# Every third probability residue moved from GpSimd to VectorE in a fused decoder layer

**Profile.** How to read it: one execution, slowest core, us unless ns; L and a number is a source line. 1 busy time by engine, 2 the same in 40 slices (tenths; PEclk the granted TensorE clock), 3 DMA queues, 4 the chain that set the end, 5 groups by cost and what they waited for, 6 DMA issues and landing times.

```text
span 406.6 us, 5800 instructions
## 1 busy us (share of the span) xinstructions
PE 338.4 (83%) x2037; PEld 265.0 (65%) x2037; DVE 234.2 (58%) x458; ACT 204.4 (50%) x328; POOL 282.3 (69%) x225
## 2 busy tenths in 40 slices
PE   0369658799988847467799898998999999999995
PEld 0247446456665635455588677886888888888883
DVE  4786687766577576655555474544543544444433
ACT  2226422389876978521665444735454454445331
POOL 3363276968878979493488786749896877986830
PEclk9999998999996969559699999999999999999999
DMA  7400000026000000000852674364664665466101
GB/s 230 155 1 0 2 0 1 6 65 172 2 6 2 6 0 2 0 2 22 235 168 67 174 195 133 95 162 115 191 172 130 177 193 166 122 164 202 61 0 52
DMA packets 53053, 37.05 MB, mean 91 GB/s; under 512 B 36025, under 2 KB 46689, under 8 KB 53025
## 3 DMA queue, kind: packets, MB, share of 16 engines
q1 hardware_dynamic: 52528, 35.93, 31.8%
q10 hardware_dynamic: 496, 0.76, 0.6%
HBM read 35.36 MB, written 1.18 MB: 90 GB/s over the span
## 4 chain that ended last, share of the span: by engine, by line
PE 65%; DVE 13%; ACT 8%; POOL 6%; issue 3%; DMA 2%; SPq 1%; POOLq 0%; DVEq 0%; ACTq 0%
PE ps L444 50%; POOL ptl L656 2%; PE ps L938 2%; DMA wraw<-in_L_attn_Wo 2%; PE ps L886 2%; ACT pt L766 2%; DVE pl L1200 2%; PE ps L942 2%; PE ps L1100 2%; DVE hl L543 2%; PE ps L959 2%; DVE mx L1331 2%; PE ps L887 2%; PE ps L962 1%; DVE stats L1133 1%
## 5 line engine op out<-in xcount | busy, mean ns | idle before, releaser
L343 POOL TENSOR_TENSOR gl<-wstage,gh 128x768 fp32r<-128x768 f32 x48 | 88.7, 1851 | 20.5 <-ACT gh L428 20.5
L356 POOL TENSOR_TENSOR tg<-sg,wb 128x512 f32<-128x512 f32 x48 | 70.1, 1461 | 26.9 <-ACT sg L414 25.1
L543 DVE TENSOR_TENSOR hl<-hf,hh 128x512 fp32r<-128x512 f32 x48 | 53.3, 1111 | 42.4 <-ACT hh L418 42.4
L444 PE MATMUL ps<-zth,gh 128*128 128x512 f32 x192 | 77.1, 402 | 0.7 <-ACT sg L414 0.7
L444 PE MATMUL ps<-ztl,gh 128*128 128x512 f32 x192 | 75.9, 395 | 0.0
L444 PE MATMUL ps<-zth,gl 128*128 128x512 f32 x192 | 75.9, 395 | 0.0
L539 DVE TENSOR_TENSOR hf<-ps,tg 128x512 f32<-128x512 f32 x48 | 33.1, 691 | 56.9 <-POOL tg L356 56.8
L418 ACT ACTIVATE hh<-hf 128x512 fp32r<-128x512 f32 x48 | 30.2, 630 | 70.3 <-DVE hf L539 70.3
L656 POOL TENSOR_TENSOR ptl<-pt,pth 128x768 f16<-128x768 f32 x32 | 52.8, 1653 | 11.1 <-ACT pth L772 10.8
L428 ACT ACTIVATE gh<-wstage 128x768 fp32r<-128x768 f32 x48 | 39.9, 839 | 21.3 <-PE ps L444 11.8
L444 PEld LDWEIGHTS ps<-zth,gh 128*128 128x128 f32 x192 | 37.0, 193 | 8.9 <-ACT sg L414 1.1
(11 more groups left out here) (154 smaller groups left out, 636.3 us busy)
## 6 DMA issues: line engine op xcount, KB each, us to landing
wstage<-in_L_ffn_w_gate SPq DMA_DIRECT2D x32, 192.0 KB, 3.8
wstage<-in_L_ffn_w_up SPq DMA_DIRECT2D x32, 192.0 KB, 4.3
wstage<-in_L_ffn_w_down SPq DMA_DIRECT2D x16, 384.0 KB, 5.0
wb<-routing_t SPq DMA_DIRECT2D x32, 192.0 KB, 3.0
wb<-routing_t SPq DMA_DIRECT2D x32, 128.0 KB, 2.9
wb<-routing_t SPq DMA_DIRECT2D x32, 64.0 KB, 2.7
xs<-in_x SPq DMA_DIRECT2D x4, 256.0 KB, 7.8
cw<-in_ctx SPq DMA_DIRECT2D x1, 1024.0 KB, 9.9
```

The lines of the kernel that those rows point to most:

```text
L343: pool.tensor_tensor(gl[:, r % 2, part], wstage[:, r % 2, part], gh[:, r % 2, part].bitcast(F32), ALU.subtract).then_inc(g["glo"], 1)
L356: pool.tensor_tensor(tg[:, q % 2], sg[:, q % 2], wb[:, r % 2, c], ALU.mult).then_inc(g["tmul"], 1)
L444: mm = pe.matmul(dst, a, b, start=first and k == 0 and j == 0, stop=last and k == n - 1 and j == 2, skip_group_check=True)
L543: dve.tensor_tensor(hl[:, q % 3], hf[:, q % 2], hh[:, q % 3].bitcast(F32), ALU.subtract).then_inc(g["hlo"], 1)
```

**Old kernel.**

| what | value |
|---|---|
| time, median of 3 runs | 408.4 us (408.3 to 410.16) |
| the profiled execution | 408.42 us, span 406.6 us |
| busy over the span | PE 83%, POOL 69%, DVE 58%, ACT 50% |
| residues on POOL (L656) | 32, from 84.4 to 164.1 us |
| busy of 20 us, 80 to 100 us | PE 18.72, ACT 16.30, POOL 14.78, DVE 12.76 |
| 100 to 120 us | PE 18.56, ACT 16.09, POOL 16.04, DVE 13.84 |
| 120 to 140 us | PE 17.60, ACT 15.28, POOL 18.13, DVE 13.79 |
| 140 to 160 us | PE 12.74, ACT 15.07, POOL 17.74, DVE 11.66 |
| granted PE clock in these four | 1.00, 1.00, 0.83, 0.83 |

**Reference program.**

```python
# x: 4 batches x 256 tokens x 256; 16 heads of 16
scores = jnp.einsum('bhqd,bhkd->bhqk', Q, K) / jnp.sqrt(jnp.float32(D_HEAD))
scores = jnp.where(causal, scores, jnp.float32(-jnp.inf))
A = jax.nn.softmax(scores, axis=-1)
AV = jnp.einsum('bhqk,bhkd->bhqd', A, V)
...
x = x + attention(layernorm(x))
x = x + cross(layernorm(x), ctx_2048)     # fp8-rounded 256 x 256 product for each batch
x = x + ffn(layernorm(x))                 # 32 experts, the 8 best of each token
```

**Change tried.** Pairs 2, 5, 8, ... 29 (10 of 32) have their residue taken by DVE, with a semaphore of its own. POOL did the residue of pair m in step m + 11; DVE does it at the end of step m + 12, behind the row maxima and the chain work of that step. The exponential and the product with the values wait for whichever engine has the pair.

```diff
+        def residue_done(eng, m):
+
+            if m % 3 == 2:
+                eng.wait_ge(g["pl16v"], (m + 1) // 3)
+            else:
+                eng.wait_ge(g["pl16"], m + 1 - (m + 1) // 3)
...
                 m = step - LAG
-                if 0 <= m < NB * NPAIR:
+                if 0 <= m < NB * NPAIR and m % 3 != 2:
                     pool.wait_ge(g["ph16"], m + 1)
                     pool.tensor_tensor(ptl[m % 3][:, :], pt[:, m % 2], pth[m % 3][:, :], ALU.subtract
                                        ).then_inc(g["pl16"], 1)
...
                     if m >= 2:
-                        act.wait_ge(g["pl16"], m - 1)
+                        residue_done(act, m - 2)
...
                 pe.wait_ge(g["ph16"], m + 1)
-                pe.wait_ge(g["pl16"], m + 1)
+                residue_done(pe, m)
...
                 chain(step)
+                m = step - LAG - 1
+                if 0 <= m < NB * NPAIR and m % 3 == 2:
+                    dve.wait_ge(g["ph16"], m + 1)
+                    dve.tensor_tensor(ptl[m % 3][:, :], pt[:, m % 2], pth[m % 3][:, :], ALU.subtract
+                                      ).then_inc(g["pl16v"], 1)
```

More of the change, by code:

```diff
@@ L228, in decoder_layer @@
         names = ("ah al ambs amxs atp av_ready avt_n bias_x cab car cen cev cs1 cs2 cs3 cs4 csb csc csf ctr ctp down e_ready "
-                 "exs fin ftp gate ghi glo hhi hlo hmul lg lmxs mng mnl mtp osums pff ph16 phh pj pl16 pll qam qev "
+                 "exs fin ftp gate ghi glo hhi hlo hmul lg lmxs mng mnl mtp osums pff ph16 phh pj pl16 pl16v pll qam qev "
                  "qs1 qs2 qs3 qs4 qsb qsc qsf qtp reps rev rev2 rin rp rtp rwt s_max s_ready silu t_ready tmul "
```

**Outcome.** Run time went up by 0.97%.

The changed kernel takes 413.58 us (median of 6 runs, 412.71 to 415.36); the kernel before, timed again beside it, takes 410.31 us (median of 6, 408.3 to 411.34). The ratio over all these runs is 1.0097, 95% interval 1.0061 to 1.0133: slower, by about 4 us. (The two medians alone lie 3.3 us, or 0.8%, apart.) The profiled executions are not typical ones: that of before (408.42 us) is near the fastest of its kind, that of after (415.36 us) the slowest of its own.

The account below looks back on a forecast made before the run. No single engine was taken to bound the attention steps; PE, ACT and DVE hand work round. Sum: 3.3 - 1.5 - 0.5 = +1.3 us on 408.4 us, so 409.7 us, with 80% between 405.5 and 412.5 us.

Parts of the forecast that it names:

- The direction: Whole kernel: forecast slower, +1.3 us on 408.4 us; slower by over 0.5% was given 0.36.
- The forecast's one loss: Attention, pairs 2 to 17: six residues on DVE delay maxima and scores, counted at half, 6 x 0.55 = 3.3 us.
- the loop of scores and maxima: Attention steps: DVE's maxima wait for PE's scores, the next scores for these maxima; a residue adds up to 1.1 us.
- The forecast's own mechanism: End of a step: a 1.6 us residue fills DVE's 0.5 us average idle gap before each pair's maxima, delaying them.
- what one residue costs on VectorE: Each moved residue: 1.6 us for 768 columns, from a 1077 ns row of 512, about what POOL needs.
- The hiding after 120 us: Busier attention steps after 120 us: slack hides some 1 to 2 us of the loss, 1.5 us in the sum.
- What GpSimd gives back: Attention's end and the chain's other POOL waits: 16.5 us of work leaves POOL, 0.5 us gain in the sum.
- the waiting exponential: Attention's end: it waits 1.45 us for POOL's residue of pair 28, which stays on POOL.
- The 0.5 us that the forecast still counted as gained: Attention's end, where POOL then waits for ACT's copy of pair 27: 0.5 us gained.
- The rival, GpSimd as the bound from 120 us on: 120 to 164 us: POOL's queue holds the steps, giving 404.3 us; faster by over 0.5% was given 0.24.

**Why the prediction was wrong.**

**The main cause.** One of the ten moved residues, pair 14's, ran at the same time as GpSimd's residue of pair 15, which had started 0.05 us earlier, and took 2.40 us instead of 0.95 us: it waited until GpSimd's was done, and the row maxima behind it, and TensorE behind these, came late. With this pair alone on VectorE the kernel was as slow as with all ten (ratio 1.009, interval 1.0054 to 1.0126, against 1.0097). With all ten on VectorE and only this overlap taken away by one added wait on GpSimd, the ratio was 1.0008 (0.9983 to 1.0033). With pair 14 alone moved and this overlap taken away it was 1.0027 (1.0004 to 1.0049), against 1.009 with it.

**The direction was right, partly by luck.** A time of +1.3 us was forecast; the ratio of 1.0097 is about +4.0 us, and 413.58 us lies above the forecast range of 405.5 to 412.5 us. That the kernel before came out at 410.31 us in the later timing, 1.9 us above the figure that the forecast was added to, takes part of the distance, but a third of the size is still all that was foreseen. The forecast's one loss was 3.3 us, for six residues that fill VectorE's gaps in the loop of scores and maxima. The loop did lose 3.6 us in the profile, but that the two are close is luck: 2.3 us of it came at one residue, 1.45 us of these from a wait for GpSimd that the forecast did not have. The forecast's own mechanism, a free residue that makes the maxima late, is there in part: 0.1 us for the first four residues together, and 0.9 us at pair 14 once the overlap was taken away.

**The step that failed: what one residue costs on VectorE, and which of them cost anything.** The forecast let VectorE's and GpSimd's residues run side by side without a price. It gave each residue 1.6 us, scaled from a 1077 ns row of 512 columns, and spread the cost over pairs 2 to 17 at 0.55 us each. Alone, a residue takes 0.90 to 0.96 us. The Trainium skill, "VectorE: DVE Perf Modes", section "The TRN2 errata — SBUF-src ops pay a fixed extra latency per instruction", gives (N + 151)/0.96 ns for an f32 addition of two tensors; an estimate by it for 768 columns is 957 ns. The trace agrees, with medians of 950 to 958 ns for this subtraction; a few rows are a little shorter, near 895 ns. Beside a GpSimd instruction it takes up to 2.40 us. The rows it was scaled from were themselves blocked: both of them (1.04 and 1.11 us) ran into a GpSimd instruction that had started earlier, and ended about 0.55 us after the end of that one. The second, in the kernel before:

```profile
82.66 0.66 POOL L311 TENSOR_TENSOR vr<-vr,vs 128x256 f32<-128x256 f32 x1 [1.15 <-ACT vs L305]
...
82.75 1.11 DVE L1200 TENSOR_TENSOR pl<-pf,ph 128x512 fp32r<-128x512 f32 x1
```

A subtraction of the same form in the expert stage (`hl`, 48 of them) spans 691 to 2106 ns for 512 columns in the kernel before, and 1077 ns is well above the shortest of these. So the price was too high for a free residue and too low for a blocked one. Four residues (pairs 2, 5, 8, 11) cost the loop of scores and maxima 0.1 us together: the distance between the maxima of the two kernels went from 1.3 to 1.4 us. Pair 5 put 0.6 us in, and two steps later its slack had taken it back. Pair 14 cost 2.3 us at once.

**The hiding after 120 us did not come.** The forecast took 1.5 us off for slack in the busier steps. There the loss grew instead, by 1.3 us: TensorE had idled 3.29 us where it idled 0.97 us before, its granted clock went to the lower level from about 123 to 136.6 us (before: about 125.6 to 132.4 us), and score matmuls took 0.80 us for 0.51 us. That the overlap made the low stretch longer fits the runs with pair 14 alone on VectorE, where the mean clock of 124 to 138 us was 0.52 with it and 0.66 without it. It does not fit all: with all ten residues moved and only this overlap taken away, TensorE idled 1.84 us, the clock was low from about 121 to 134 us, nearly as long as in the changed kernel, and the loop still lost 1.3 us over pairs 28 to 30. No run changed the clock by itself, so this share is argued and not shown.

**What GpSimd gives back: the work was right, the gain was not there.** Its residues fell by 16.3 us of work and its waits for ScalarE's copies rose by 16.9 us. At the attention's end the forecast said that moving pairs 26 and 29 would leave the waiting exponential where it was. It waits 1.69 us for GpSimd's residue now and waited 1.45 us before. The 0.5 us that the forecast still counted as gained did not come: the changed kernel was 4.9 us behind at the last row maxima and 4.9 us behind at the attention's end. Pair 26's residue on VectorE ended at 156.60 us, and on GpSimd it had ended at 151.57 us, 156.5 us with the 4.9 us that the kernel was behind by then; it was to end later than on GpSimd, and did by 0.1 us.

**The rival, GpSimd as the bound from 120 us on, is out.** It would have made the kernel 4.1 us faster, a ratio of 0.990. With all ten moved and the overlap at pair 14 taken away the ratio was 1.0008 (0.9983 to 1.0033); with pairs 14 and 17 left on GpSimd and the other eight moved, it was 1.0019 (0.9997 to 1.0042). No variant was faster than before.

**What stays open.** Putting pair 14 back alone left a ratio of 1.0047, with a new overlap at pair 17 (2.18 us); with both back it was 1.0019. The step from one to the other fits the overlap, but the intervals (1.0022 to 1.0071, 0.9997 to 1.0042) overlap. With all ten residues moved and no overlap at pair 14 the profile still shows 2.2 us lost in the loop, 1.4 us less than with it, while the median time fell by 2.6 us (413.58 to 410.98 us). The rest is not explained, as one profile per kernel does not show the spread from run to run of 2 us and more. The 2.08 us row of pair 29 was not tested by itself, and neither was a GpSimd instruction of the chain (`xqb`) that took 2.01 us instead of 1.28 us beside VectorE's residue of pair 20 and kept TensorE waiting 1.08 us, in the kernel with pairs 14 and 17 left on GpSimd.

**What to carry to other kernels.**

Work moved from GpSimd to VectorE is not free of the engine it leaves. Here a VectorE subtraction that started 0.05 us behind a GpSimd one, both with their inputs in SBUF, stood still until the other was done and took 2.40 us for 0.95 us. So these two engines do not meet only at semaphores: look in the trace for what the other engine runs at the new place, and price both the free and the blocked duration. Take the price from the shortest row of its form, and treat a spread between shortest and longest as a sign of blocking, not as noise. The place matters more than the load: one blocked row ahead of a hand-over that TensorE waits for made the kernel as slow as all ten moves together (ratios 1.009 and 1.0097), and with one ordering wait on the engine with slack the ratio of all ten was 1.0008.

**What the hardware showed that was not expected.**

The blocking passes on. When VectorE's residue ran at last (until 122.98 us in the changed kernel), GpSimd's next instruction, the 128x2 power, took 1.41 us instead of 0.70 us. Even a two-column VectorE instruction is caught: with pair 14's residue put ahead of the chain work, `rs_in` took 0.89 us instead of 0.17 us and ended 0.02 us after the GpSimd residue that was under way. The kernel before has such rows too: its `rs_in` takes 0.17 to 1.29 us. The Trainium skill, "SBUF — State Buffer", section "Who interferes with whom", lets `tensor_scalar` instructions of VectorE contend with GpSimd too, where they run in a mode that uses both ports; the 0.89 us row fits that, though no run here shows the mode.
